# Ten one-hot tables, another wait of GpSimd, and another order of layers and Gram blocks in a recommendation tower

**Profile.** One profiled execution on the slowest core, in us unless ns is written; L12 is line 12 of the kernel. 1 busy time (PEld: TensorE's weight loads), 2 busy tenths in 40 slices (PEclk: granted clock), 3 DMA queues, 4 the chain that ended last, 5 costly groups with the idle time before them and its releaser, 6 DMA issues.

```text
span 148.9 us, 2098 instructions
## 1 busy us (share of the span) xinstructions
PE 129.6 (87%) x766; PEld 108.8 (73%) x766; DVE 86.5 (58%) x165; ACT 82.0 (55%) x151; POOL 59.3 (40%) x71
## 2 busy tenths in 40 slices
PE   5959999999999999988917999998890899799991
PEld 5837776667666665758917999896990998699880
DVE  6399999999999999921360136306236004335212
ACT  5298999999998999614262137014126012334310
POOL 5717274745555406474563647557460000000000
PEclk9977999999999999999995699999999559999999
DMA  4964532443452990111101011111110000000000
GB/s 133 352 251 165 176 116 96 176 139 98 160 187 80 318 269 26 40 53 35 53 26 51 18 35 53 35 57 35 35 46 7 4 0 0 0 0 4 0 0 3
DMA packets 4952, 12.41 MB, mean 83 GB/s; under 512 B 1567, under 2 KB 1827, under 8 KB 4942
## 3 DMA queue, kind: packets, MB, share of 16 engines
q1 hardware_dynamic: 3000, 8.32, 16.3%
q0 software_dynamic: 1920, 3.94, 9.0%
q10 hardware_dynamic: 22, 0.02, 0.1%
HBM read 12.27 MB, written 0.00 MB: 82 GB/s over the span
## 4 chain that ended last, share of the span: by engine, by line
PE 72%; ACT 15%; issue 9%; DVE 1%; POOL 0%; POOLq 0%; ACTq 0%; DVEq 0%
PE bank L521 22%; PE gram L550 22%; PE bank L570 11%; PE bank L582 5%; ACT xT L407 4%; PE bank L492 3%; ACT distance L369 3%; PE bank L567 3%; PE gram L504 3%; PE bank L533 3%; ACT parts L359 3%; ACT pairs L390 3%; ACT onehot L373 1%; DVE stage L442 1%; ACT stage L383 1%
## 5 line engine op out<-in xcount | busy, mean ns | idle before, releaser
L278 POOL DMA_INDIRECT gath<-in_tbl,idx x60 | 58.0, 967 | 50.5 <-DMA gath<-in_tbl,idx 34.6
L521 PE MATMUL bank<-onehot,parts 128*128 128x512 f32 x176 | 46.6, 411 | 3.7 <-ACT onehot L373 1.7
L431 DVE TENSOR_SCALAR onehot<-gram,row 128x512 fp32r<-128x512 f32 x66 | 45.2, 737 | 0.4 <-PE gram L504 0.4
L521 PEld LDWEIGHTS bank<-onehot,parts 128*128 128x128 f32 x176 | 32.8, 195 | 14.9 <-issue 4.4
L550 PE MATMUL gram<-xT 128*128 128x108 f32 x256 | 32.0, 290 | 6.9 <-issue 4.8
L550 PEld LDWEIGHTS gram<-xT 128*128 128x128 f32 x256 | 31.4, 206 | 7.7 <-issue 5.2
L407 ACT COPY xT<-bank 128x512 f32<-128x512 f32 (+1 forms) x24 | 24.2, 1041 | 14.0 <-PE bank L533 8.8
L442 DVE COPY_PREDICATED stage<-overlaid,gram 128x416 f32<-128x416 int32 x16 | 9.8, 615 | 31.8 <-ACT stage L383 30.7
L383 ACT COPY stage<-gram 128x448 f32<-128x448 f32 x16 | 8.5, 532 | 25.7 <-PE gram L550 24.5
L570 PE MATMUL bank<-pairs,wp 128*128 128x128 f32 (+1 forms) x128 | 19.3, 301 | 0.0
L570 PEld LDWEIGHTS bank<-pairs,wp 128*128 128x128 f32 (+1 forms) x128 | 18.1, 218 | 0.0
(11 more groups left out here) (36 smaller groups left out, 65.0 us busy)
## 6 DMA issues: line engine op xcount, KB each, us to landing
table<-in_tbl SPq DMA_DIRECT2D x11, 512.0 KB, 3.3
gath<-in_tbl,idx POOLq DMA_INDIRECT x60
wp<-in_w_pairs SPq DMA_DIRECT2D x1, 512.0 KB
w_sb<-in_w SPq DMA_DIRECT2D x1, 512.0 KB, 7.8
wp<-in_w_pairs SPq DMA_DIRECT2D x1, 384.0 KB
dense_sb<-in_dense SPq DMA_DIRECT2D x1, 256.0 KB
wd<-in_w_dense_a SPq DMA_DIRECT2D x1, 256.0 KB, 6.6
wd<-in_w_dense_b SPq DMA_DIRECT2D x1, 256.0 KB, 6.9
```

The source lines that it names most:

```text
L278: nc.gpsimd.indirect_dma_start(gath[:, t % 2, s, :], None, tables[GATHERED[s]], bass.IndirectOffsetOnAxis(idx[:, t * TABLES + GATHERED[s]: ...
L431: last = nc.vector.tensor_scalar(onehot[:, i % 2, c, :], bcast_bank(i, "vector"), row[:, c:c + 1], None, ALU.is_equal)
L521: last = nc.tensor.matmul(dst[:], parts[:, i % 2, part, c * DIM:(c + 1) * DIM], onehot[:, i % 2, c, :], start=(c == 0 and part == 0), stop ...
```

**Old kernel.**

| what | value |
|---|---|
| time, median of 3 (lowest to highest) | 149.81 us (149.09 to 149.85) |
| the profiled execution: time, span | 150.6 us, 148.9 us |
| TensorE busy | 129.6 us (87%) |
| VectorE / ScalarE / GpSimd busy | 86.5 / 82.0 / 59.3 us |
| mean granted TensorE clock | 0.943 |
| ScalarE busy, 20 to 60 us | 39.1 of 40 us |
| TensorE: one-hot matmuls end, Gram of tile 0 starts | 66.2 us, 67.4 us |
| waits between tile 2's transposes and its Gram block, and from there to its layer 1 | 2.2 us, 3.7 us |
| layer 1 of tile 2 (granted clock 0.53 to 0.79) / of tile 0 (1.00) | 7.7 us / 4.5 us |
| the same two waits in tile 3 | 2.7 us, 3.5 us |
| gathers: count, GpSimd busy, idle for a landing | 60, 58.0 us, 34.6 us in 14 waits |
| first gather to second group's first gather / last gather starts | 3.0 to 11.1 us / 109.9 us |

**Task.**

```python
e = jnp.stack([tbl_0[ids[:, 0]], ..., tbl_25[ids[:, 25]]], axis=1)      # (512, 26, 128)
combined = jnp.concatenate([dense_features[:, None, :], e], axis=1)     # 27 features
interactions = jnp.einsum('bfd,bgd->bfg', combined, combined)
z = jnp.concatenate([dense_features, interactions[:, iu, ju]], axis=1)  # iu, ju: triu(27, k=1)
h = jnp.concatenate([z, dense_features], axis=1)                        # 607 columns
h = jnp.maximum(h @ W_top1 + b_top1, 0.0)                               # 512
h = jnp.maximum(h @ W_top2 + b_top2, 0.0)                               # 256
y = h @ W_top3
```

**Change tried.** Table 25 is gathered instead of multiplied, so there are ten one-hot tables and four full groups of gathers per tile. `gath` holds three tiles instead of two. The last gather of a group has a semaphore of its own, and GpSimd goes on to the next group when all but the last have landed; before, it waited for every gather of the group. The first table's one-hots are made ahead of its cast; VectorE takes over two small copies from ScalarE and clears `xT` in two pieces. All eight groups of tiles 0 and 1 are taken between one-hot tables; transposes and layers of other tiles lie between the Gram blocks. The transposes of warm-up go from 24 to 9; ten stand behind the first `bcast`, and the thirty ahead of the last tile's layer 1 are gone.

```diff
--- before.py
+++ after.py
@@ -36,7 +36,7 @@
 ROWS = [1250, 1000, 1250, 125000, 12500, 1250, 1000, 1000, 12500, 12500, 1000, 1250, 12500,
         1000, 12500, 1000, 1000, 1250, 12500, 12500, 1250, 1000, 1000, 12500, 1000, 1000]
 
-ONEHOT = [1, 6, 7, 10, 13, 15, 16, 21, 22, 24, 25]
+ONEHOT = [1, 6, 7, 10, 13, 15, 16, 21, 22, 24]
 GATHERED = [t for t in range(TABLES) if t not in ONEHOT]
 NOH, NG = len(ONEHOT), len(GATHERED)
 CHUNKS = 8
@@ -55,13 +55,13 @@
 GROUP = 4
 GROUPS = [list(range(g, min(g + GROUP, NG))) for g in range(0, NG, GROUP)]
 RING = 4
-GROUP_BEHIND = {1: 1, 3: 1, 4: 1, 6: 1, 7: 1, 9: 1, 10: 1}
-LANDED_BEFORE_NEXT = (0, 1, 2, 3)
-WARM_UP = 24
+GROUP_BEHIND = {1: 1, 2: 1, 3: 1, 4: 1, 6: 1, 7: 1, 8: 1, 9: 1}
+WARM_UP = 9
 HALVES = 2
 SPREAD_REGION = {"vector": 0, "scalar": 1}
 SCALAR_CHUNKS = 1
-FILL = 30
+FILL = 10
+GATHER_TILES = 3
 
 
 def class_vectors(k):
@@ -90,7 +90,8 @@
     def rest(i):
         return [("bcast", i), ("mark", i, 0), ("cast", i, 1), ("mark", i, 1)] if i < NOH else []
 
-    steps = front(0) + rest(0) + front(1) + rest(1)
+    steps = [("bcast", 0), ("mark", 0, 0), ("cast", 0, 0), ("mark", 0, 1), ("cast", 0, 1)]
+    steps += front(1) + rest(1)
     for i in range(NOH):
         steps += front(i + 2) + [("onehot", i)] + rest(i + 2)
         if i == 0:
@@ -98,13 +99,15 @@
         steps += take(TILES, GROUP_BEHIND.get(i, 0))
 
     def grams(t):
-        return take(t, len(GROUPS)) + [("gram", t, u) for u in range(len(UNITS))]
-
-    def layers(t):
-        return [("layer1", t, 0), ("layer1", t, 1), ("layer2", t)]
-
-    steps += grams(0) + grams(1) + layers(0) + layers(1)
-    steps += grams(2) + layers(2) + grams(3) + layers(3)
+        return [("gram", t, u) for u in range(len(UNITS))]
+
+    def layer1(t):
+        return [("layer1", t, 0), ("layer1", t, 1)]
+
+    steps += take(1, 2 * len(GROUPS)) + grams(0) + grams(1)
+    steps += layer1(0) + take(2, 4) + [("layer2", 0)] + grams(2)
+    steps += take(3, 2) + layer1(1) + take(3, 1) + [("layer2", 1)] + take(3, 1) + grams(3)
+    steps += layer1(2) + [("layer1", 3, 0), ("layer2", 2), ("layer1", 3, 1), ("layer2", 3)]
     return steps + [("turn",)]
 
 
@@ -149,7 +152,7 @@
         minus_row = sb("minus_row", [P, CHUNKS])
         ident = sb("ident", [P, P])
         dense_sb = sb("dense_sb", [P, TILES, DIM])
-        gath = sb("gath", [P, 2, NG, DIM])
+        gath = sb("gath", [P, GATHER_TILES, NG, DIM])
         xT = sb("xT", [P, TILES, QUADS, 4, SLOTS])
         table = sb("table", [P, 3, CHUNKS * DIM])
         parts = sb("parts", [P, 2, PARTS, CHUNKS * DIM], F32R)
@@ -188,7 +191,8 @@
         w2_loaded = sem("w2_loaded")
         b2_loaded = sem("b2_loaded")
         w3_loaded = sem("w3_loaded")
-        rows_in = [[sem(f"rows_in{p}_{g}") for g in range(len(GROUPS))] for p in range(2)]
+        rows_in = [[sem(f"rows_in{p}_{g}") for g in range(len(GROUPS))] for p in range(TILES)]
+        last_row_in = [[sem(f"last_row_in{p}_{g}") for g in range(len(GROUPS))] for p in range(TILES)]
         ident_zeroed = sem("ident_zeroed")
         ident_ready = sem("ident_ready")
         row_ready = sem("row_ready")
@@ -271,18 +275,17 @@
             pool.wait_ge(idx_loaded, 16)
             for t in range(TILES):
                 for g, group in enumerate(GROUPS):
-                    if t >= 2:
-
-                        pool.wait_ge(bank_full, USE[("group", t - 2, g)] + 1)
+                    if t >= GATHER_TILES:
+
+                        pool.wait_ge(bank_full, USE[("group", t - GATHER_TILES, g)] + 1)
                     for s in group:
+                        landed = last_row_in if s == group[-1] else rows_in
                         nc.gpsimd.indirect_dma_start(
-                            gath[:, t % 2, s, :], None, tables[GATHERED[s]],
+                            gath[:, t % GATHER_TILES, s, :], None, tables[GATHERED[s]],
                             bass.IndirectOffsetOnAxis(
                                 idx[:, t * TABLES + GATHERED[s]:t * TABLES + GATHERED[s] + 1].bitcast(U32), 0),
-                        ).then_inc(rows_in[t % 2][g], 16)
-                    if g in LANDED_BEFORE_NEXT:
-
-                        pool.wait_ge(rows_in[t % 2][g], 16 * len(group) * (t // 2 + 1))
+                        ).then_inc(landed[t][g], 16)
+                    pool.wait_ge(rows_in[t][g], 16 * (len(group) - 1))
 
         def unit_columns(s, first, n):
 
@@ -339,10 +342,6 @@
         @block.scalar
         def _(act):
             act.dma_start(ids_in[:], ids_rows).then_inc(ids_loaded, 16)
-            act.wait_ge(ident_ready, 1)
-            nc.scalar.copy(pick[:], ident[0:NOH, 0:NOH]).then_inc(pick_ready, 1)
-            act.wait_ge(ids_loaded, 16)
-            nc.scalar.copy(ids_r[:], ids_in[:]).then_inc(ids_rounded, 1)
             act.wait_ge(minus_row_ready, 1)
             for s in STEPS:
                 if s in USE and EMPTIED_BY[s] == "scalar":
@@ -408,7 +407,12 @@
 
         @block.vector
         def _(dve):
-            nc.vector.memset(xT[:, :, :, :, FEATURES:SLOTS], 0.0).then_inc(pads_zeroed, 1)
+            dve.wait_ge(ident_ready, 1)
+            nc.vector.tensor_copy(pick[:], ident[0:NOH, 0:NOH]).then_inc(pick_ready, 1)
+            nc.vector.memset(xT[:, 0, :, :, FEATURES:SLOTS], 0.0).then_inc(pads_zeroed, 1)
+            dve.wait_ge(ids_loaded, 16)
+            nc.vector.tensor_copy(ids_r[:], ids_in[:]).then_inc(ids_rounded, 1)
+            nc.vector.memset(xT[:, 1:TILES, :, :, FEATURES:SLOTS], 0.0).then_inc(pads_zeroed, 1)
             dve.wait_ge(row_ready, 1)
             dve.wait_ge(mask_filled, 3)
             for j in range(1, 4):
@@ -504,6 +508,9 @@
                         last = nc.tensor.matmul(bcast_bank(i, engine), pick[:, i:i + 1].broadcast_to([NOH, P]),
                                                 ids_r[:], start=True, stop=True)
                     last.then_inc(bcast_full, 1)
+                    if i == 0:
+                        for _ in range(FILL):
+                            nc.tensor.transpose(bank[0][:, 0:P], ident[:], ident[:])
                 if s[0] == "dense":
                     pe.wait_ge(dense_loaded, 16)
                     for t in range(TILES):
@@ -528,15 +535,16 @@
                 elif s[0] == "group":
                     _, t, g = s
 
-                    pe.wait_ge(rows_in[t % 2][g], 16 * len(GROUPS[g]) * (t // 2 + 1))
+                    pe.wait_ge(rows_in[t][g], 16 * (len(GROUPS[g]) - 1))
+                    pe.wait_ge(last_row_in[t][g], 16)
                     for n, slot in enumerate(GROUPS[g]):
-                        last = nc.tensor.transpose(dst[:, n * P:(n + 1) * P], gath[:, t % 2, slot, :], ident[:])
+                        last = nc.tensor.transpose(dst[:, n * P:(n + 1) * P], gath[:, t % GATHER_TILES, slot, :], ident[:])
                     last.then_inc(bank_full, 1)
                 elif s[0] == "gram":
                     _, t, u = s
                     n = len(UNITS) * t + u
                     if n == 0:
-                        pe.wait_ge(pads_zeroed, 1)
+                        pe.wait_ge(pads_zeroed, 2)
                     if u == 0:
 
                         wait_emptied(max(USE[x] for x in USE if x[0] in ("dense", "onehot") or
@@ -556,9 +564,6 @@
                         pe.wait_ge(wd_summed, 1)
                         pe.wait_ge(denseT_copied, 1)
                         pe.wait_ge(wp_loaded, 32)
-                    if (t, half) == (TILES - 1, 0):
-                        for _ in range(FILL):
-                            nc.tensor.transpose(dst[:, 0:P], ident[:], ident[:])
                     for engine in moved:
                         pe.wait_ge(moved[engine], t + 1)
                     for n in range(H1 // P // HALVES):
```

**Predicted.** ScalarE was taken as about full until 67 us, then TensorE as waiting at every hand-over, with gathers keeping pace. 149.8 - 4.4 - 5.6 - 8.7 - 4.6 + 3.5 = 130 us, range 125.5 to 137.

**Effect.** Change in run time: +7.4%.

The changed kernel takes 162.0 us (median of 10 runs, 160.05 to 179.56) against 149.6 us (148.99 to 150.56): a ratio of 1.074, 95% interval 1.070 to 1.078, so it is slower.

The account below looks back on a forecast made before the run.

Parts of the forecast that it names:

- not waiting for the last one saves about 1.25 us per group: GpSimd's gathers: shorter waits bring a group to 5.2 to 6 us, the sixteenth landing near 98 us.
- My way to a slower kernel: Gathers: groups stay at 8.1 us, the last lands near 133 us, kernel takes 157 us; slower given 0.03.
- The gain by the new order: Gram blocks and layers: other tiles' work fills TensorE's waits; 5.6 us at tile 1, 8.7 and 4.6 us in tiles 2, 3.
- ScalarE's lighter load: Until 67 us: one table fewer saves 4.9 us, earlier one-hots 0.5 us, an eighth group costs 1.0 us; together 4.4 us.
- 5.6 us for tile 1: Between and in Gram blocks of tiles 0 and 1: wait and lower clock go, 6.6 us less 1 us for a delayed copy.
- 8.7 + 4.6 us for tiles 2 and 3: Waits and tile 2's lower clock go behind other tiles' work; 0.5 us lost to a copy, 1.6 us stays in tile 3.
- 3.5 us given back for crowded queues: VectorE and ScalarE hold copies, staging and hidden units in one order; with the last layers' chain this costs 3.5 us.

**Why the prediction was wrong.**

I predicted 130 us (125.5 to 137), faster with a chance of 0.95; measured were 162 us against 149.6 us.

**The main cause.** GpSimd's new wait brings four gathers into 5.2 us instead of 6.5 us, and at that pace the other engines barely work: between 65 and 99 us ScalarE got TensorE's finished units up to 30 us late, and the three compute engines stood for nearly all of it, until GpSimd's last gather was out; the granted clock fell to half meanwhile. The new wait alone, put into the kernel before, took 174.3 us against 151.2 us. The same with about 0.2 us more between two gathers (a scratch clear of 0.2 us and its wait, 1.44 us instead of 1.25 us from start to start) took 149.4 us. In the changed kernel that spacing alone brought 162 us to 140.6 us. Both times the wait, its semaphores, the overlap of groups and the order of the work stayed as they were, so none of these is the cause by itself. What changed is the pace, and the pace is the best account of all runs. It isn't fully separated, since the scratch clear also makes GpSimd stop and wait ahead of every gather, and no run had such a stop at the old pace. Bursts of four gathers 1.25 us apart are harmless when a pause follows: with the full wait put back into the changed kernel (groups of 7.0 us, no scratch clear) the stall was gone too, and the time 152.4 us.

**The step that failed** was "not waiting for the last one saves about 1.25 us per group", taken as a gain that costs nobody else anything: the sum has no term for what closer gathers do to the other engines, and they cost 32.6 us (below). Its own numbers were right: groups of 5.2 us where I had 5.2 to 6, the last gather started at 97.0 us and had landed by about 99 us where I had 98. But I treated gathers as work that TensorE and ScalarE only wait for. The 1.82 us for which GpSimd stood idle per group looked like waste and was room. My way to a slower kernel had the danger reversed: it took gathers that stay slow at 8.1 us per group, and the harm came from fast ones.

**The gain by the new order** came as forecast wherever the gathers didn't hold up the others. The span in three stretches, in us:

| stretch | before | forecast | as made | with the gathers spaced |
|---|---|---|---|---|
| up to the start of tile 0's Gram block | 67.4 | 63.0 | 61.9 | 62.3 |
| from there to the end of tile 1's Gram block | 21.7 | 16.1 | 48.7 | 15.9 |
| from there to the end | 59.8 | 50.0 | 47.9 | 57.9 |
| span | 148.9 | 129.1 | 158.5 | 136.1 |

The forecast is the span before less the terms of my sum: 4.4 us for ScalarE's lighter load, 5.6 us for tile 1, and 8.7 + 4.6 us for tiles 2 and 3 less 3.5 us given back for crowded queues. As made, the whole loss lies in the second stretch, 32.6 us over the forecast; the last one, with no gathers left, was 2.1 us better than forecast. With the gathers spaced (140.6 us) the second stretch was as forecast and the last one 7.9 us over it. TensorE took 11.5 us there from the end of tile 0's layer 1 to the start of tile 2's Gram block, against 3.5 us as made: it did nothing from 86.8 to 90.0 us, when a late ScalarE copy began, and then ran at a granted clock of 0.63. That is the small remainder of the stall. Even without it 130 us were out of reach at this pace: the last rows landed at 109.6 us, and from their transposes to the end there are 25.3 us of work, so an estimate from these rows is a span of at least 135 us. The forecast span would have needed the rows at about 104 us, which is a group of gathers in about 5.5 us, near the paces that stalled.

**The gathers' room.** In the changed kernel with the old full wait, groups of gathers took 7.0 us instead of the 6.5 us of the quiet part before, the 64 gathers were out at 119.8 us where the 60 of before were at 110.8 us, and TensorE waited 12.4 us for rows: 152.4 us against 151.2 us, no gain at all. Without tile 3's gathers the same kernel took 138.1 us. So the one table moved from one-hots to gathers, and the order that uses rows earlier, need the faster gathers that the new wait was to give; the wait in this form took the gain and more.

**What stays open** is what the gathers take from the others. It isn't DMA bandwidth (49 GB/s and a DMA share of 0.17 from 60 to 100 us as made, 43 GB/s and 0.16 with the spacing). Matmuls that wait for nothing came 0.7 and 2.1 us apart, and counts arrived up to 30 us late, so issue and signals both suffered; some shared path of instructions or signals that catches up only when gathers pause would fit, but no run isolates it. The traces hold one more sign of such a path: from 66 to 98 us they record 83 increments of semaphores by DMA in the changed kernel, and 168 with the full wait put back, though fewer gathers were made in it. Whether this crowding of the counts is the cause, an effect, or a matter of recording them isn't shown; every execution on record has a recorded span and clock, so no run here tells whether the recording itself takes part. Nor is the pace at which the stall sets in known more closely than between 5.2 to 5.6 us (stall) and 5.9 us (small leftovers) for four gathers.

**What to carry to other kernels.**

Idle time of GpSimd between gathers is not free to fill: after tightening a gather loop, look first whether the copies on other engines still start right after their releaser. If a wait appears whose releaser ended long before, try to space the gathers first; here 0.2 us per gather brought 162 us down to 140.6 us. And try such a wait alone before it is bundled with a new order that depends on it.

**What the runs showed of the hardware.**

- Indirect gathers of 128 rows, started 1.31 us apart on average without a longer pause, all but stopped TensorE, ScalarE and VectorE; bursts of up to four 1.25 us apart with 1.75 us or more of idle time between bursts did them no visible harm in the kernel before (149.6 us), and 1.48 us on average did little (140.6 us in the changed kernel, 149.4 us in the one before).
- The stall came where the groups were short. In the changed kernel they took 6.1 to 8.5 us, but for one of 5.3 us, until 51 us, and the first late copy came at 65 us, after they had stayed at 5.2 to 5.6 us; with the old order the first ones took 7.5, 5.5, 5.3 and 5.6 us, and ScalarE began a cast 2 us late at 29.4 us. So some 14 to 20 us of short groups went ahead of the first late signals. That the loads of the one-hot tables stretched the early groups fits, but was not tried.
- The Trainium skill, page "SBUF — State Buffer", section "Who interferes with whom", says that only the port pair of VectorE and GpSimd causes contention, and that TensorE and ScalarE never wait on anyone. For SBUF ports that may hold, and no run here measures a port; but TensorE's matmuls 2.1 us apart and ScalarE's copies 30 us late show that both can be held up by something that GpSimd's gathers do, so a reader can't conclude from that rule that a gather loop leaves them alone.
